# Issuing the next tile's loads ahead of the previous tile's store, in two loops

## The diff under test

In both loops the store of tile t is moved behind the load(s) of tile t+1 in SyncE's order; the store of the last tile follows the loop. The waits of each load and each store stay as they were, and so do the buffers.

```diff
--- before.py
+++ after.py
@@ -516,6 +516,11 @@
                             for i in range(4)]
                     prA = eC(nc.psum_tensor("prA%d" % seq, [P, 512], F32))
                     prB = eC(nc.psum_tensor("prB%d" % seq, [P, 512], F32))
+                    def c_store(t):
+                        S.add("sy", lambda sy, t=t: sy.dma_start(
+                            out=g["x2_h"][P * t:P * (t + 1), :], in_=x2_t[t % 2][:]),
+                            waits=["c_x2%d" % t], inc="SX%d" % (t % 2), ev="c_x2st%d" % t)
+
                     for tt in range(16):
                         t = t0 + tt
                         b = t % 2
@@ -525,6 +530,8 @@
                         S.add("sy", lambda sy, t=t, b=b: sy.dma_start(
                             out=xa[b][:], in_=g["x"][P * t:P * (t + 1), :]),
                             waits=ldw, inc="XA%d" % b, ev="c_x%d" % t)
+                        if tt >= 1:
+                            c_store(t - 1)
                         xnw = ["c_x%d" % t, S.gev("c_x2%d" % (t - 2), "V")]
                         if tt < 2:
                             xnw.append(S.gev("a_xn1%d" % (t0 + 14 + tt), "V"))
@@ -607,14 +614,12 @@
                                 waits=["c_xq%d_%d" % (t, 2 + hh)] +
                                       (["c_xn%d" % t] if hh == 0 else []), inc="V",
                                 ev=("c_x2%d" % t) if hh == 1 else None)
-                        S.add("sy", lambda sy, t=t, b=b: sy.dma_start(
-                            out=g["x2_h"][P * t:P * (t + 1), :], in_=x2_t[b][:]),
-                            waits=["c_x2%d" % t], inc="SX%d" % b, ev="c_x2st%d" % t)
                         S.add("sc", lambda sc, b=b: sc.activation(x2w[:], x2_t[b][:], AF.Square),
                               waits=["c_x2%d" % t, S.gev("c_ssq%d" % (t - 1), "V")],
                               inc="SC", ev="c_x2sq%d" % t)
                         S.add("v", lambda v, t=t: v.reduce_sum(ssq2_all[:, t:t + 1], x2w[:], AX),
                               waits=["c_x2sq%d" % t], inc="V", ev="c_ssq%d" % t)
+                    c_store(t0 + 15)
 
                 S.mark("pC%d" % seq)
         def make_quant_tiles(e_, tag, W):
@@ -1171,6 +1176,11 @@
                           (["a2_u31_5", "a2_hst31", "a2_hst30", "a2_q31_3",
                             "a2_fme31_21"] if ic == 0 else []),
                     inc="TD", ev="wqdT%d" % ic)
+            def b_store(t):
+                S.add("sy", lambda sy, t=t: sy.dma_start(
+                    out=g["out"][P * t:P * (t + 1), :], in_=otl[t % 2][:]),
+                    waits=["b_out%d" % t], inc="SO%d" % (t % 2), ev="b_ost%d" % t)
+
             for t in range(NT):
                 b = t % 2
                 S.add("sy", lambda sy, t=t, b=b: sy.dma_start(
@@ -1187,6 +1197,8 @@
                 S.add("sy", lambda sy, t=t, b=b: sy.dma_start(
                     out=xa[b][:], in_=g["x"][P * t:P * (t + 1), :]),
                     waits=ldw, inc="XA%d" % b, ev="b_x%d" % t)
+                if t >= 1:
+                    b_store(t - 1)
                 for hh in range(2):
                     for ic in range(22):
                         mw = []
@@ -1214,9 +1226,7 @@
                       waits=["b_t%d" % t, "b_x%d" % t] +
                             (["b_ost%d" % (t - 2)] if t >= 2 else []),
                       inc="V", ev="b_out%d" % t)
-                S.add("sy", lambda sy, t=t, b=b: sy.dma_start(
-                    out=g["out"][P * t:P * (t + 1), :], in_=otl[b][:]),
-                    waits=["b_out%d" % t], inc="SO%d" % b, ev="b_ost%d" % t)
+            b_store(NT - 1)
 
         import os
         _tr = os.environ.get("KTRUNC", "")
```

## The computation

```python
xn = layernorm(x)
q, k, v = split_heads(rmsnorm(xn, scale1) @ qkv_w.T)      # 16 heads of 64
q, k = exp(-0.5 * q * q), exp(-0.5 * k * k)
kv = einsum('bhnd,bhne->bhde', k, v)
z = 1.0 / (einsum('bhnd,bhd->bhn', q, k.sum(2)) + 1e-06)
x2 = xn + gamma * (merge_heads(einsum('bhnd,bhde,bhn->bhne', q, kv, z)) @ proj_w.T + proj_b)
s = x2 + gamma * (gelu(rmsnorm(x2, scale2) @ conv1_w.T + conv1_b) @ conv2_w.T + conv2_b)
h = silu(fp4(xn) @ fp4(w_gate).T) * (fp4(xn) @ fp4(w_up).T)   # 2816 wide
out = x + s * silu(fp4(h) @ fp4(w_down).T)
```

## The kernel as it stood

| | before |
|---|---|
| median time, us (2 runs: 8218.15 to 8264.04) | 8241.09 |
| the profiled execution's own time, us | 8167.76 |
| its span, slowest core, us | 8166.2 |
| spans of the 8 cores, us | 8128.6 to 8166.2 |
| TensorE, VectorE, ScalarE busy, share of the span | 33%, 49%, 25% |
| last loop: loads of hln issued (L1176), first to last of 32, us | 7427.6 to 8138.5 |
| last loop, from 7440 to 8140 us: TensorE busy, us; mean granted clock; GB/s | 359.27; 0.73; 88 |
| first loop, waits of ScalarE for xa at L531 | 90.3 us in 30 waits |

### One profiled run, no edit

The page is one execution under the profiler, slowest core; times in us unless marked ns, Lnnn a source line. Parts: engine busy times, 40 slices in busy tenths (PEclk is TensorE's granted clock), DMA queues, the critical chain, the costliest instruction groups (busy, mean ns, idle before and its releaser), DMA issues.

```text
span 8166.2 us, 60171 instructions; the slowest of 8 cores (8128.6 to 8166.2 us)
## 1 busy us (share of the span) xinstructions
PE 2678.5 (33%) x10905; PEld 1137.0 (14%) x11098; DVE 4016.4 (49%) x9696; ACT 2061.2 (25%) x4067; POOL 3.2 (0%) x13
## 2 busy tenths in 40 slices
PE   1165466423023217400323332312222222223555
PEld 0022122111011103200111111101111111111222
DVE  0301310336777681487444444387777777772111
ACT  0232233212222222221222222133333333331000
POOL 0000000000000000000000000000000000000000
PEclk9987678666566658755666666655555555556777
DMA  7400110030111010012111111200001100003222
GB/s 97 123 24 16 44 34 18 31 77 30 39 36 35 29 40 22 34 39 60 46 55 54 55 45 54 86 24 36 36 36 39 45 36 36 36 36 93 90 90 83
DMA packets 227713, 396.20 MB, mean 49 GB/s; under 512 B 147861, under 2 KB 147989, under 8 KB 217626
## 3 DMA queue, kind: packets, MB, share of 16 engines
q1 hardware_dynamic: 226778, 375.57, 14.3%
q0 software_dynamic: 576, 16.78, 1.8%
HBM read 246.44 MB, written 145.33 MB: 48 GB/s over the span
## 4 chain that ended last, share of the span: by engine, by line
PE 28%; issue 24%; DVE 21%; ACT 11%; DMA 10%; SPq 5%; DVEq 1%; ACTq 0%
PE d_ps L1196 5%; PE gps L1049 4%; PE ups L1105 4%; PE kvg_ps L394 4%; DMA xa<-x 4%; PE c1ps L905 3%; DMA hln<-hqT_h 2%; SPq L195 2%; PE c2ps L928 2%; DMA xqu<-xqT_h 1%; PE q_ps L443 1%; PE prA L581 1%; DVE gld L1117 1%; DMA winw<-L_ffn_w_up 1%; PE prB L581 1%
## 5 line engine op out<-in xcount | busy, mean ns | idle before, releaser
L1137 PE MATMUL xp4t<-ident_b,hq 128*128 128x128 bf16 x704 | 178.5, 261 | 1367.2 <-ACT hqf L1143 1317.6
L1028 PE MATMUL xp3t<-ident_b,xq 128*128 128x128 bf16 x256 | 67.7, 265 | 1396.4 <-DVE xq L723 1367.2
L1196 PE MATMUL d_ps<-wqdT,hln 128*128 128x512 bf16 x1379 | 378.2, 440 | 387.0 <-DMA hln<-hqT_h 384.6
L1105 PE MATMUL ups<-wquT,xqu 128*128 128x512 bf16 (+1 forms) x1504 | 362.7, 408 | 239.1 <-DMA xqu<-xqT_h 204.3
L1011 DVE TENSOR_SCALAR xn<-xa,rstd_all,mrs_all 128x1024 f32<-128x1024 f32 x32 | 26.0, 812 | 763.1 <-DMA xa<-x 763.1
L363 DVE SCALAR_TENSOR_TENSOR xn<-xn,rstd_all,rep_s 128x1024 bf16<-128x1024 f32 x32 | 41.1, 1284 | 692.0 <-ACT xn L352 692.0
L1211 DVE TENSOR_TENSOR gfl<-gfl,sfl 128x1024 f32<-128x1024 f32 x32 | 39.2, 1225 | 693.0 <-ACT sfl L1208 693.0
L1049 PE MATMUL gps<-wqgT,xqf 128*128 128x512 bf16 (+1 forms) x1504 | 364.6, 410 | 31.7 <-ACT xqf L1035 31.7
L885 PE MATMUL xp2t<-ident_b,xn 128*128 128x128 bf16 x256 | 65.1, 265 | 938.3 <-DVE xn L873 401.1
L1117 DVE TENSOR_TENSOR gld<-gld,up 128x2816 f32<-128x2816 f32 x32 | 98.9, 3092 | 541.0 <-ACT up L1114 541.0
L684 ACT ACTIVATE qb_sgn<-qb_u 128x704 f32<-128x704 f32 x128 | 101.1, 790 | 898.8 <-DVE qb_u L677 898.0
(11 more groups left out here) (243 smaller groups left out, 7000.3 us busy)
## 6 DMA issues: line engine op xcount, KB each, us to landing
xa<-x SPq DMA_DIRECT2D x160, 512.0 KB, 4.0
gate_h<-gate SPq DMA_DIRECT2D x32, 1408.0 KB, 5.7
gld<-gate_h SPq DMA_DIRECT2D x32, 1408.0 KB, 6.9
hqT_h<-hqf SPq DMA_DIRECT2D x32, 704.0 KB, 3.8
hln<-hqT_h SPq DMA_DIRECT2D x32, 704.0 KB, 5.3
out<-otl SPq DMA_DIRECT2D x32, 512.0 KB, 3.0
winw<-L_ffn_w_gate SPq DMA_DIRECT2D x22, 512.0 KB, 3.6
winw<-L_ffn_w_up SPq DMA_DIRECT2D x22, 512.0 KB, 3.6
```

The costliest lines, as they stand in the source:

```text
L1105: S.add("pe", lambda pe, b=b, ic=ic, cgo=cgo, cgw=cgw, cgi=cgi: pe.matmul(u_ps[cgi % 4][:, 0:cgw], xqu[b][:, P * ic:P * (ic + 1)], wquT[:, ...
L1137: S.add("pe", lambda pe, b=b, ic=ic: pe.transpose(xp4_ps[ic % 2], hq[b][:, P * ic:P * (ic + 1)], ident_b[:]), waits=tw, inc="PE", ev="a2_t ...
L1196: S.add("pe", lambda pe, b=b, t=t, ic=ic, hh=hh: pe.matmul(d_ps[2 * (t % 2) + hh][:], hln[b][:, P * ic:P * (ic + 1)], wqdT[:, D * ic + 512 ...
```

## Expected

It took two last-loop tiles to need at least 10.9 us plus one tile's products, and VectorE's chain to bound the first loop. 8241 - 372 - 27 = 7842 us, put at 7835 for the uncertain base, range 7760 to 7920.

## On the chip

New time over old: 0.9488, so faster.

The kernel now takes 7821.16 us (median of 11 runs, 7748.33 to 7893.88), against 8238.45 us before (10 runs). The ratio is 0.9488, with a 95% interval from 0.9442 to 0.9535: about 417 us less between the medians. The medians take in all runs; the ratio leaves out three of the kernel after in which cores of one die, or of both, ran longer at a lower granted clock. The two loops that the diff touches account for it. The table gives the length of each, for the 8 cores of each profiled execution, read as the time from the first to the last square in the first loop (with the stage between its two halves, which the change doesn't touch) and from the first to the last silu in the last loop.

What follows compares the result with a forecast made beforehand.

Steps and rivals of the forecast that it cites:

- The last loop: Last loop: loads land during the previous tile's products, so the period falls from 22.9 to 10.9 us, saving 372 us.
- The bound that stays: Last loop: the load for tile t+2 stays behind tile t's store; two tiles take at least 10.9 us plus one tile's products.
- The pace: Last loop: products that hardly pause keep 0.21 us each instead of 0.43 at first, so 44 take 9.3 us.
- the case that the slow pace stays: Last loop: all 44 products stay at 0.43 us each, 18.9 us per tile; the kernel would be near 8115 us.
- The first loop: Attention output stage: with xa early, xn precedes the transposes and their first copy comes 0.9 us sooner, 27 us over 30 tiles.
- The way to the other side: Last loop: eight cores fetching at twice 90 GB/s stretch loads past 27 us each, about 8260 us; chance of slower 0.005.

## Afterwards

### Why the prediction was right

It said 7835 us, in a range from 7760 to 7920, and faster; the kernel takes 7821 us. The main cause of the gain is the last loop's load of hln. SyncE works in order, and the loads of a tile stood behind the store of the tile before, which waits for that tile's last sum; so TensorE stood for about 11 us between two tiles. With the loads ahead of the store the loop fell from 709 to 721 us to 325 to 355 us; with the loads of sln and xa alone ahead, and hln behind the store, the kernel took 0.9992 of the time of before (0.9969 to 1.0015), and with hln alone ahead 0.9606 (0.9544 to 0.9668). The mechanism was the one foretold. That the figure is only 14 us off is in part luck: the kernel before itself had medians from 8196 to 8241 us in different comparisons.

- **The last loop.** Foreseen: 372 us, from a period (the time from one tile to the next) of 22.9 us to one of 10.9. Measured: 388 us, and 0.9558 of the time of before with this loop alone changed. A tile went from 715 / 31 = 23.1 us to 327 / 31 = 10.5: of these 12.6 us, about 10.3 are the wait, which went from 11.1 us on average to 0.8 on the six cores with the full clock, and 2.3 the products, which went from 12.0 us to 9.7. The prediction read 12.6 us off one tile, which was one of the longest.
- **The bound that stays.** The prediction said that the load for tile t+2 still goes out behind the store of tile t, so that two tiles take at least a chain of 10.9 us and one tile's products. It worked out a period of 10.1 us at the fast pace and 12.6 at the old one, and took 10.9 in between without a working. On the six cores with the full clock the chain, from the end of one tile's products to the start of the products two tiles on, did stay: 11.3 us on average. With products of 9.7 us that makes (11.3 + 9.7) / 2 = 10.5 us, which is the 326 us of the loop over 31 steps. With hln alone ahead, where hln goes out 1.3 us later and lands 1 us later, the chain took 14.2 us on the four cores whose clock never stood at 0.81 in the loop, and of the 50 to 60 us by which their loop was longer about 45 are that chain's.
- **The pace.** It was said that an engine that hardly pauses keeps 0.21 us per product. The granted clock in the last loop rose from 0.73 to 0.99 or 1.00 on six cores, and a product took 0.22 us; on two cores it was 0.81 for most of the loop, and there the products alone set the period (11.5 us). The Trainium skill, in "TensorE: Matmul & The Clock Gate", section "HAM oscillation — how this bites in real kernels", says that a long wait for a load in every tile sends TensorE back to half its clock, so that each tile starts slow again. The trace agrees, with 0.43 us per product after a wait of 10.9 us and 0.21 us later in the tile, while after waits of 0.4 to 1.7 us a tile's products kept the fast pace. The pace is the smaller part: with products that nobody reads put into the wait, in the order of before, the granted clock was 0.98 and only about 55 of the 388 us were gained (ratio 0.9945, 0.9907 to 0.9982). For the case that the slow pace stays the prediction gave 8115 us, which leaves the first loop's 27 us out; with them its own terms make 8241 - 31 x (22.9 - 18.9) - 27 = 8090.
- **The first loop.** Foreseen: 27 us, from a copy that comes 0.9 us sooner in each of 30 tiles. Measured: the copy comes 1.0 us sooner and the loop is 31 us shorter; with this loop alone changed the kernel takes 0.9957 of the time of before (0.9940 to 0.9973). This term was right.
- **The way to the other side** was that eight cores, fetching at twice the rate, stretch the loads to over 27 us. Throughput did double, from 88 GB/s to 179 to 195 GB/s per core, but a load of hln lands after 5.4 us at the median, where it took 5.3. The loads were not stretched.

### What to carry to other kernels

In an engine that issues loads and stores in order, two buffers prefetch nothing if a store that waits for the end of a tile stands ahead of the next tile's loads: issue the loads first, and the one that the busiest engine waits for first among them (with the two other loads between the store and the next hln that one went out 1.3 us later; the order among loads that all go ahead wasn't varied by itself). To size the gain, read the chain from a tile's last product to the next one's first, and then ask what still stands behind that store: here it is the load of the tile after next, and half of that chain and a tile's products is the new period, unless the products alone take longer, as on the two cores at 0.81 of the clock. Count the clock in as well: an engine that no longer waits also works faster, here 9.7 instead of about 12.0 us per tile.

### What was not expected

The granted clock of the last loop differed between cores of one die. From 7540 to 7580 us cores 0 and 1 had 1.00 and cores 2 and 3 had 0.81, with all four in their products; on the other die cores 4 to 7 had 0.99 or 1.00 from 7500 to 7700 us. The Trainium skill, in "TensorE: Matmul & The Clock Gate", section "Seeing it yourself", tells of a limit on current that takes a whole die to 13/16 of the clock when three of its cores do dense products. The clock records here have just that value, 0.8125, but on two cores of four: both had it from about 7477 to 7639 us, lost it, and had it again from about 7700. With hln alone ahead it fell on cores 0 and 1 and, later, on 4 and 5; with the last loop alone changed no core had it in that loop. What chose the pairs, and whether it is that limit, no run here shows. It cost the two cores about 28 us (354 and 355 against 326 us).

The stages between the two loops, whose instructions the change leaves alone, took 5664 to 5685 us in the profiled execution before and 5684 to 5754 us in the one after. On some cores that is more than the first loop's gain, so the parts were read loop by loop and from the timed comparisons, and not from two spans. With the last loop alone changed, which comes behind these stages, they took 5671 to 5749 us, so it doesn't take the first loop's new order to lengthen them. What made those stages differ was not looked into.
